# A four-layer graph network with feed-forward blocks: layer 2's combine, layer 2's projection and the bias of layer 0 rearranged

## The chip, the cores and the metric

The kernel runs on one core of a Trainium2 chip. The metric is the device time of one execution in microseconds (us); lower is better. A core has five engines that each work through their own stream of instructions in order: TensorE (PE; its weight loads are shown apart as PEld), VectorE (DVE), ScalarE (ACT), GpSimd (POOL) and SyncE (SP). The engines meet through semaphores; transfers run on 16 DMA engines.

## The reference, cut to what matters

There are 3125 nodes of 256 features and 50,000 edges. Each of four layers does `x = x + gnn(layernorm(x))` and then `x = x + ffn(layernorm(x))`. The parts that the change touches:

```python
# layer 0, graph part
norm = deg_inv_sqrt[src] * deg_inv_sqrt[dst]
out = segment_sum(h[src] * norm[:, None], dst) + b          # h = x @ W.T
return relu(out)
# layer 0, feed-forward: 8 experts, the best 2 of each row, plus one shared expert
# layer 1, graph part: msg = relu(x[src] + edge_attr), summed over dst
# layer 2, graph part: every row is projected by W_s and by W_t
proj_s, proj_t = feature @ W_s.T, feature @ W_t.T
e = leaky_relu(proj_s[src] + proj_t[dst]) @ W_attn.T        # softmax of e, then a sum
# layer 2, feed-forward: 16 experts, the best 2 of each row
y = x + sum(topk_w * (relu(x @ w1 + b1) @ w2 + b2)[chosen])
return (y - mean(y)) / sqrt(var(y) + eps) * gamma + beta
```

## The kernel before

The rows lie in on-chip memory as 25 tiles of 125 rows (`T` = 25, `PT` = 125, `D` = 256, float32). The edges are sorted by node into 415 tiles of 128 (`NTE`). Each class of the program is a stage with one method per engine (`vector`, `scalar`, `tensor`, `gpsimd`, `sync`), which writes that engine's instructions out in order by hand; there is no planner. Between stages all engines meet at a barrier (`K.meet`), 27 in all, so a stage takes as long as its slowest chain, and time gained in one stage can't be lost in the next, except through work that is moved.

In the loops, an index `i` counts iterations and work of the tile `i - n` is issued in iteration `i` ("n late"). `wait_ge(*mark.n(k))` waits for the k-th count of a mark, `then_inc` adds to it. A ring is a set of buffers that are used in turn.

**Edge sum of layer 0** (`EdgeSum`, L1135; output in `L0Out`, L1217). For each edge tile POOL gathers 128 rows (L1156, ring of 8), DVE makes a 0/1 matrix (L1175), PE multiplies, and DVE adds the product to the rows of one node tile (L1187). DVE also does one step of another sort in each iteration (`beside`), which at one iteration contains a long group of wide instructions (L405 to L425). When the sum is done, DVE alone makes four instructions per node tile: rows times 1/sqrt(degree) plus bias (L1230), relu and add to x (L1234), and the two of the statistics for the next normalization (L1238, L1242). In the meantime POOL and SP move 28 tiles of edge attributes into sorted order (`EdgeRows`: SP loads, POOL scatters, L1066). The other edge-attribute tiles are moved elsewhere, most of them beside layer 0's experts.

**Layer 0's experts** (`Moe`, `expert_*`, L1709 on): 56 expert tiles of 128 rows. For each, POOL gathers the rows (L1716), then issues three edge scatters and one source scatter, with a wait for PE's tile k-6 before the last two. PE does the two products.

**L2Project** (L2351). Per tile: DVE normalizes (L274), PE turns the tile (`transpose`, L1109), ACT copies the turned tile out (`turn`, L1116), PE multiplies by two matrices (L1122), ACT copies both products out (`stored`), DVE makes a score (L2456), and each of the two products is split into three bfloat16 parts: ACT casts the first (c=0), DVE subtracts it (L2448), ACT casts the second (c=1, L2489), DVE subtracts it, POOL casts the third (L2403). SP stores. In an iteration DVE does first the c=1 subtractions (5 late), the c=0 ones (4 late), the score (3 late) and last the normalization of tile i; ACT does c=1, c=0, `stored` and last `turn`; PE multiplies tile i-1 before it turns tile i.

**Layer 2's feed-forward** (`Moe` with layer 2): scores, grouping, 64 expert tiles, then the combine (`combine_*`, L1862 on). In the combine, per row tile: POOL gathers the two expert outputs (L1867, ring of 8), PE turns the tile's mask (L1979), ACT copies it out (L1987, two buffers), PE multiplies it by the bias matrix (L1975, two PSUM banks), ACT makes the normalized x ("base row", L1991), DVE adds the first output times its weight to the bias (L1896), adds the second (L1900), adds the base row (L2098, in `post_norm`) and takes statistics (L247, L249). On PE the product for tile t comes ahead of the turning of tile t+1. After every five tiles come a square root on ACT, five normalizations on ACT (`normal_rows`, L1935), and on DVE two wide instructions (`gained_rows`, L1946 and L1949) with statistics for the next layer; POOL adds beta to x for five tiles (`moved_rows`, L1881). The combines of layers 0 and 1 use the same code without the base rows.

Of the kernel before, what the change touches and what calls it, by code (L numbers as in the profile page):

```python
# [1134 lines left out]
class EdgeSum:  # L1135
# [4 lines left out]
    def __init__(self, K, acc, edge_rows=None, beside=None):  # L1140
        self.K, self.acc, self.edge_rows, self.beside = K, acc, edge_rows, beside
# [25 lines left out]
    def vector(self, v):  # L1167
        K, acc = self.K, self.acc
        at = Offsets(K, ENG.DVE, K.wiD, 24 * 256)
        for i in range(1, NTE + self.LAG):  # L1170
# [10 lines left out]
            if i >= self.LAG:  # L1181
# [35 lines left out]
class L0Out:  # L1217


    def __init__(self, K, acc, t_b):  # L1220
        self.K, self.acc, self.t_b = K, acc, t_b
        self.scaled, self.joined, self.counted, self.known = (K.mark(T) for _ in range(4))

    def vector(self, v):
        K = self.K
        v.wait_ge(*self.t_b)
        for i in range(T + 3):
            if i < T:
                at = self.acc[0:PT, i * D:(i + 1) * D]
                v.scalar_tensor_tensor(out=at, in0=at, scalar=K.dis[0:PT, i:i + 1], in1=K.wb[0:PT, :], op0=ALU.mult, op1=ALU.add).then_inc(*self.scaled.up)  # L1230
            if 1 <= i < T + 1:
                t = i - 1
                v.wait_ge(*self.scaled.n(t + 1))
                v.scalar_tensor_tensor(out=K.xt(t), in0=self.acc[0:PT, t * D:(t + 1) * D], scalar=0.0, in1=K.xt(t), op0=ALU.max, op1=ALU.add).then_inc(*self.joined.up)  # L1234
            if 2 <= i < T + 2:
                t = i - 2
                v.wait_ge(*self.joined.n(t + 1))
                v.bn_stats(K.st[0:PT, 6 * t:6 * t + 6], K.xt(t)).then_inc(*self.counted.up)  # L1238
            if i >= 3:
                t = i - 3  # L1240
# [5 lines left out]
class Moe:  # L1246


    def __init__(self, K, layer, E, top, F, NT, key, router, rbias, ecols, shared=False, post=None, side=None):
# [80 lines left out]
        self.y_out = K.ring(self.RY2, NT)  # L1330
        K.close()
# [3 lines left out]
        self.mkT, self.tmp = [g(128) for _ in range(2)], [g(D) for _ in range(2)]  # L1335
        self.y_in = K.ring(8, C, "gather")
        self.c_flip, self.c_turn, self.c_bias = (K.mark(T) for _ in range(3))
        self.shift, self.back = g(T), g(T)
# [6 lines left out]
        if layer == 2:  # L1345
            self.ycol = K.W(T * D)
            self.gam, self.bet = K.W(D), K.W(D)
            self.t_g, self.t_be = K.ticket(), K.ticket()
            self.c_first, self.c_base, self.c_moved, self.c_norm = K.mark(1), K.mark(T), K.mark(T // 5), K.mark(T)
# [359 lines left out]
    def expert_gpsimd(self, g):  # L1709
        K = self.K  # L1710
        for k in range(self.NT):
# [5 lines left out]
            if self.shared and k >= 2:  # L1717
# [3 lines left out]
                self.side.edges.gpsimd(g, 1)  # L1721
                self.side.source.gpsimd(g, 1)
            elif self.side and k >= 2:
                self.side.gpsimd(g, 1)

    def expert_sync(self, s):
# [3 lines left out]
        else:  # L1730
            for k in range(self.NT):
# [8 lines left out]
    def expert_vector(self, v):  # L1740
        K, NT, nh, hc, nch = self.K, self.NT, self.nh, self.hc, self.nch
        at = Offsets(K, ENG.DVE, self.wi2, (self.E - 1) * nch, 64)
        if self.narrow:
# [83 lines left out]
    def expert_scalar(self, a):  # L1827
# [4 lines left out]
        for i in range(NT + self.LS + 1):  # L1832
# [5 lines left out]
            if self.LH <= i < NT + self.LH:  # L1838
# [23 lines left out]
    def combine_gpsimd(self, g):  # L1862
        K = self.K
        for c in range(self.C):
# [4 lines left out]
            if self.layer == 2 and c >= 10 and c % 10 == 9:  # L1869
                self.moved_rows(g, c // 10 - 1)  # L1870
        if self.layer == 2:
            self.moved_rows(g, T // 5 - 1)
# [10 lines left out]
    def combine_vector(self, v):  # L1883
        K, own, top = self.K, self.K.own_v, self.top
        if self.layer == 2:
            v.scalar_tensor_tensor(out=self.shift[0:PT, :], in0=K.mv[0:PT, :].rearrange("p (t c) -> p t c", c=2)[:, :, 0], scalar=-1.0,
                                   in1=K.rs[0:PT, :], op0=ALU.mult, op1=ALU.mult).then_inc(*self.c_first.up)
        for i in range(2, T + 2):
            if i >= 2:
                t = i - 2  # L1890
                tp = self.tmp[t % 2][0:PT, :]
                bias = K.bank[2 + t % 2][0:PT, 0:D]
                v.wait_ge(*self.c_bias.n(t + 1))
                v.wait_ge(*self.y_in.n(top * t))
                if top == 2:
# [4 lines left out]
                    v.scalar_tensor_tensor(out=tp, in0=self.yr[(2 * t + 1) % self.RY][0:PT, :], scalar=self.wB[0:PT, t:t + 1], in1=tp,  # L1900
# [65 lines left out]
    def combine_tensor(self, p):  # L1966
        K, E = self.K, self.E
        p.wait_ge(*self.t_b2)
        for i in range(T + 1):
            if i >= 1:  # L1970
                t = i - 1
                p.wait_ge(*self.c_turn.n(t + 1))
                if t >= 2:
                    p.wait_ge(*self.c_row.n(self.top * (t - 1)))
                p.matmul(K.bank[2 + t % 2][0:PT, 0:D], self.mkT[t % 2][0:E, 0:PT], self.b2[0:E, :], start=True, stop=True).then_inc(*self.c_bias.up)  # L1975
# [5 lines left out]
    def combine_scalar(self, a):  # L1981
        K, E = self.K, self.E
        for t in range(T):
            a.wait_ge(*self.c_flip.n(t + 1))
            if t >= 2:
                a.wait_ge(*self.c_bias.n(t - 1))
            a.activation(self.mkT[t % 2][0:E, 0:PT], K.bank[t % 2][0:E, 0:PT], ACT.Copy).then_inc(*self.c_turn.up)  # L1987
            if self.layer == 2:
                if t == 0:
                    a.wait_ge(*self.c_first.n(1))  # L1990
                a.activation(self.ycol[0:PT, t * D:(t + 1) * D], K.xt(t), ACT.Identity, scale=K.rs[0:PT, t:t + 1],  # L1991
                             bias=self.shift[0:PT, t:t + 1]).then_inc(*self.c_base.up)
# [4 lines left out]
        if self.layer in (0, 2):  # L1997
            self.five_roots(a, T // 5 - 1)
            self.normal_rows(a, T // 5 - 1)

# [8 lines left out]
    def sync(self, s):  # L2009
# [12 lines left out]
        if self.layer == 2:  # L2022
            load(s, self.t_g, self.gam, self.K.a["L2f_gam"])
            load(s, self.t_be, self.bet, self.K.a["L2f_bet"])
# [70 lines left out]
def post_norm(K, v, moe, t, tp):  # L2095
    o = moe.ycol[0:PT, t * D:(t + 1) * D]
    v.wait_ge(*moe.c_base.n(t + 1))
    v.tensor_tensor(o, o, tp, ALU.add).then_inc(*K.own_v.up)  # L2098
    v.wait_ge(*K.own_v.all)
# [251 lines left out]
class L2Project(Project):  # L2351


    RT, RS = 6, 6
# [50 lines left out]
    def sync(self, s):  # L2405
# [4 lines left out]
        for i in range(T + 3):  # L2410
# [3 lines left out]
            if i >= 3:  # L2414
                t = i - 3
# [10 lines left out]
    def vector(self, v):  # L2426
# [13 lines left out]
        for i in range(T + 6):  # L2440
            for c, late in ((1, 5), (0, 4)):
# [8 lines left out]
            if 3 <= i < T + 3:  # L2450
                t = i - 3
                o = self.whole(t, 1)
                v.wait_ge(*self.stored.n(2 * t + 2))
                if t:
                    v.wait_ge(*self.score.n(t))
                v.scalar_tensor_tensor(out=self.jk2[0:PT, :], in0=o[:, 0:D], scalar=0.2, in1=self.wat[0:PT, :], op0=ALU.mult, op1=ALU.mult,  # L2456
                                       accum_out=o[:, D:DL]).then_inc(*self.score.up)
            if i < T:
                self.normalize(v, i)
# [13 lines left out]
    def scalar(self, a):  # L2473
        self.stats.scalar(a)
        a.wait_ge(*self.cleared.n(1))
        for i in range(T + 6):
            for c, late in ((1, 5), (0, 4)):
# [12 lines left out]
            if 2 <= i < T + 2:  # L2490
                t = i - 2
                a.wait_ge(*self.product.n(t + 1))
                if t >= self.RT:
                    a.wait_ge(*self.less[0].n(2 * (t - self.RT) + 2))
                    a.wait_ge(*self.tabT.n(t - self.RT))
                for m in range(2):
                    a.activation(self.whole(t, m)[:, 0:D], self.K.bank[2 + 2 * m + t % 2][0:PT, 0:D], ACT.Copy).then_inc(*self.stored.up)
            if i < T:
                self.turn(a, i)

    def tensor(self, p):
        p.wait_ge(*self.t_s)
        p.wait_ge(*self.t_t)
        for i in range(T + 1):
            if i >= 1:
# [5 lines left out]
            if i < T:  # L2511
                self.transpose(p, i)
# [1280 lines left out]
def build(nc, a, out):  # L3793
    ctx = ExitStack()
    with ctx:
# [7 lines left out]
        l0_sum = EdgeSum(K, sort.acc, beside=sort_s)  # L3803
# [304 lines left out]
```

## Time and profile before

| | |
|---|---|
| runs | 5383.89, 5395.4, 5396.68 us; median 5395.4 us |
| profiled execution | 5385.56 us, its span 5383.8 us, mean granted PE clock 0.870 |
| busy | PE 80%, PEld 53%, DVE 64%, ACT 43%, POOL 63% of the span |
| stages, by the barriers (us) | L0 edge sum and its output 295 to 863; L0 experts 1068 to 1488, combine to 1563; L1 combine 2459 to 2508; L2Project 2508 to 2616; L2 experts 3868 to 4121, combine 4121 to 4224 |

The span is the traced part of the execution. Line numbers (L1230) are those of the kernel before. "Idle" in a row is the time in which that engine waited just before the instruction, and the arrow names what released it.

### The profile page before, as it was taken

The numbers are of one execution on the slowest core, as the hardware profiler recorded it, in microseconds if no ns is written. First come the engines' busy times: TensorE is split into PE (matmuls) and PEld (weight loads), VectorE is DVE, ScalarE is ACT, GpSimd is POOL, SyncE is SP. The second block draws the span as 40 slices with busy tenths as digits, with TensorE's granted clock in tenths as the row PEclk, the third lists the DMA queues.
The fourth block names the chain that finished last, engine by engine and source line by source line (L and its number), as shares of the span: only waits on it lengthen the run. The fifth ranks groups of instructions, "written<-read, shape, count | busy, mean of one in ns | idle before, by whom it ended". The sixth has DMA issues, their size and how long they took to land. (4 is left out here: it accounts for less than half of the span.)

```text
span 5383.8 us, 88205 instructions
## 1 busy us (share of the span) xinstructions
PE 4323.1 (80%) x20038; PEld 2841.6 (53%) x20038; DVE 3468.7 (64%) x12148; ACT 2292.2 (43%) x7903; POOL 3376.3 (63%) x3669
## 2 busy tenths in 40 slices
PE   6977776999956778656799968888697588879968
PEld 4533335899923335443455546666596333336635
DVE  8977884411067776545555558888523688878885
ACT  6910552233323333322455545554243355555531
POOL 7777775676567775552577757776123377758840
PEclk8976998999957666767999989999698799999988
DMA  2443336698757775143444458988374388887700
GB/s 70 153 148 104 105 106 194 220 310 292 232 155 207 205 205 124 51 121 85 122 130 129 130 130 281 287 277 258 105 212 145 107 231 232 232 211 233 229 20 24
DMA packets 529542, 916.62 MB, mean 170 GB/s; under 512 B 97061, under 2 KB 379636, under 8 KB 520596
## 3 DMA queue, kind: packets, MB, share of 16 engines
q0 software_dynamic: 154432, 449.76, 30.1%
q1 hardware_dynamic: 337954, 352.88, 21.0%
q10 hardware_dynamic: 36658, 108.34, 6.4%
q8 instruction: 190, 3.11, 0.2%
q14 instruction: 308, 2.52, 0.2%
HBM read 741.02 MB, written 169.60 MB: 169 GB/s over the span
## 5 line engine op out<-in xcount | busy, mean ns | idle before, releaser
L1156 POOL DMA_INDIRECT small<-tabA,idxD x830 | 804.2, 969 | 264.3 <-issue 146.3
L1212 PE MATMUL bank<-small 128*125 128x256 f32 x1660 | 732.4, 553 | 289.7 <-DVE small L1175 178.2
L1212 PEld LDWEIGHTS bank<-small 128*125 128x125 f32 x1660 | 334.6, 250 | 683.6 <-issue 374.0
L3192 POOL DMA_INDIRECT small<-tabC,idxD x415 | 407.8, 983 | 185.8 <-DVEq L202 59.7
L2930 POOL DMA_INDIRECT big<-tabB,idxD x415 | 399.5, 963 | 171.2 <-issue 88.7
L1066 POOL DMA_INDIRECT eaS<-edge,rowE x391 | 392.8, 1005 | 163.5 <-issue 114.1
L2656 POOL DMA_INDIRECT big<-tabT,edge x415 | 403.2, 972 | 128.7 <-issue 105.4
L1761 DVE COPY small<-bank 128x256 f32<-128x256 f32 x176 | 74.8, 425 | 625.3 <-PE bank L1818 605.9
L1187 DVE TENSOR_TENSOR big<-big,bank 125x256 f32 x830 | 346.8, 418 | 146.1 <-PE bank L1212 128.9
L3270 PE MATMUL bank<-big,cst 128*125 128x512 f32 x830 | 425.0, 593 | 0.5 <-ACT big L3257 0.5
L1716 POOL DMA_INDIRECT small<-tabA,small x176 | 168.1, 955 | 366.2 <-PE bank L1794 189.1
L3256 ACT ACTIVATE big<-cst,small 128x128 f32<-128x128 f32 x830 | 287.1, 394 | 231.7 <-DMA small<-tabC,idxD 229.7
L1807 PE MATMUL bank<-small,big 128*128 128x128 f32 x3040 | 379.4, 280 | 4.6 <-issue 4.1
L1818 PE MATMUL bank<-big 128*128 x1520 | 364.3, 385 | 16.4 <-issue 11.3
L1807 PEld LDWEIGHTS bank<-small,big 128*128 128x128 f32 x3040 | 365.0, 197 | 5.5 <-issue 4.5
L1201 ACT ACTIVATE small<-small 128x256 f32<-128x256 f32 x415 | 172.9, 417 | 372.7 <-DVE small L1180 372.7
L951 ACT ACTIVATE small<-small,big 128x128 f16<-128x128 f16 x448 | 155.4, 394 | 384.2 <-DVE small L940 382.4
L1847 ACT ACTIVATE big<-bank,small 128x128 f32<-128x128 f32 (+1 forms) x760 | 220.8, 367 | 228.1 <-PE bank L1807 222.9
L1818 PEld LDWEIGHTS bank<-big 128*128 128x128 f32 x1520 | 278.9, 193 | 49.0 <-issue 18.6
L2676 DVE SCALAR_TENSOR_TENSOR small<-bank,big 128x256 f32<-128x256 f32 x415 | 163.4, 422 | 218.7 <-PE bank L2754 218.0
L3351 POOL TENSOR_TENSOR big<-big 128x256 f32<-128x256 f32 x415 | 240.2, 617 | 85.0 <-ACT big L3423 84.1
L2519 PE MATMUL bank<-big,small 125*128 x1245 | 212.7, 279 | 89.7 <-issue 35.5
(534 smaller groups left out, 10887.5 us busy)
## 6 DMA issues: line engine op xcount, KB each, us to landing
big<-in_L_w ACTq DMA_DIRECT2D x56, 1024.0 KB
small<-eaS SPq DMA_DIRECT2D x415, 128.0 KB
eaS<-small SPq DMA_DIRECT2D x415, 128.0 KB, 3.4
big<-eaS SPq DMA_DIRECT2D x415, 128.0 KB, 3.6
edge<-in_ea SPq DMA_DIRECT2D x390, 128.0 KB
big<-in_L2f_w ACTq DMA_DIRECT2D x64, 512.0 KB
big<-rowsD SPq DMA_DIRECT2D x104, 256.0 KB, 4.3
ytab<-small SPq DMA_DIRECT2D x120, 128.0 KB
```

The costliest lines, as they stand in the source:

```text
L1066: g.indirect_dma_start(out=K.eaS, out_offset=bass.IndirectOffsetOnAxis(ap=self.rowE[:, c:c + 1], axis=0), in_=self.buf[c % self.NB], in_of ...
L1156: g.indirect_dma_start(out=self.gb[k % self.RG], out_offset=None, in_=K.tabA, in_offset=row_index(K.idxD, k)).then_inc(*self.got.up(k))
L1187: v.tensor_tensor(rows, rows, K.bank[k % 4][0:PT, 0:D], ALU.add).then_inc(*self.added.up)
L1212: p.matmul(self.K.bank[k % 4][0:PT, 0:D], self.oh[k % self.RO][:, 0:PT], self.gb[k % self.RG], start=True, stop=True).then_inc(*self.summe ...
L1807: m = p.matmul(self.hidden(k, hf)[:, j * 128:j * 128 + 128], w1[:, c * F + f * 128:c * F + f * 128 + 128], xT[:, c, :], start=(c == 0), st ...
L1818: m = p.matmul(K.bank[6 + k % 2][:, 0:D], self.hT[k % self.RT][:, f * 128:(f + 1) * 128], K.big[:, bass.ds(where + f * D, D)], start=(f == ...
L2656: g.indirect_dma_start(out=self.rows(k)[:, 0, :], out_offset=None, in_=K.tabT, in_offset=row_index(K.idxS, k)).then_inc(*self.got.up(k))
L2930: g.indirect_dma_start(out=self.gb[k % self.RB], out_offset=None, in_=K.tabB, in_offset=row_index(K.idxD, k)).then_inc(*self.got.up(k))
L3192: g.indirect_dma_start(out=self.gb[k % self.RG], out_offset=None, in_=K.tabC, in_offset=row_index(K.idxD, k)).then_inc(*self.got.up(k))
L3256: a.activation(self.diagonals(k, h, 1), K.ident, ACT.Copy, scale=gb[:, D + h:D + h + 1])
L3270: p.matmul(b, K.ones[:, 0:PT], self.dg[k % self.RD], start=False, stop=True).then_inc(*self.field.up)
L3351: g.tensor_tensor(rows, rows, self.pr.EX[:, 4 * k:4 * k + 4].unsqueeze(2).broadcast_to([128, 4, 64]), ALU.mult).then_inc(*self.weighted.up)
```

## The change

- **Layer 0's bias.** The sum gets the output stage as `out`. In the iterations of the first 25 edge tiles DVE also adds the bias divided by 1/sqrt(degree) to one node tile each (`base`). After the sum ACT does relu with that scale, DVE adds to x and takes the statistics. The 28 edge tiles go from this stage to layer 0's experts, where each odd expert tile now has four instead of three.
- **L2Project.** The order in each iteration is now: DVE normalize (tile i), score (3 late), c=0 (5 late), c=1 (7 late); ACT `turn`, `stored`, c=0 (4 late), c=1 (6 late); PE turns tile i before it multiplies tile i-1. Rings of 7 and 8 instead of 6 and 6. SP stores the second table 5 instead of 3 late.
- **Layer 2's feed-forward.** The base rows are made by ACT in the expert stage (one in every second expert tile), POOL's five additions of beta are issued there too, and the loads of gamma and beta and the small DVE instruction for the shift are moved to the start of that stage. In the combine, PE adds the base row to the bias product (a product with the identity that accumulates), so that DVE's addition L2098 goes. Masks and PSUM banks are four deep, in all three combines.

```diff
@@ EdgeSum.vector
+                if self.out and 1 <= k < T + 1:
+                    v.wait_ge(*self.out.based.n(k))
                 v.tensor_tensor(rows, rows, K.bank[k % 4][0:PT, 0:D], ALU.add).then_inc(*self.added.up)
+                if self.out and k < T:
+                    self.out.base(v, k, self.added.n(k + 1))
@@ L0Out
+    def base(self, v, t, added):
+        ...
+        v.scalar_tensor_tensor(out=self.rows(t), in0=K.wb[0:PT, :], scalar=self.root[0:PT, t:t + 1], in1=self.rows(t),
+                               op0=ALU.mult, op1=ALU.add).then_inc(*self.based.up)
+    def scalar(self, a, added):
+        ...
+            a.activation(self.rows(t), self.rows(t), ACT.Relu, scale=K.dis[0:PT, t:t + 1]).then_inc(*self.scaled.up)
     def vector(self, v):
-                v.scalar_tensor_tensor(out=at, in0=at, scalar=K.dis[0:PT, i:i + 1], in1=K.wb[0:PT, :], ...)
-                v.scalar_tensor_tensor(out=K.xt(t), in0=self.acc[...], scalar=0.0, in1=K.xt(t), op0=ALU.max, op1=ALU.add)
+                v.wait_ge(*self.scaled.n(i + 1))
+                v.tensor_tensor(K.xt(i), K.xt(i), self.rows(i), ALU.add).then_inc(*self.joined.up)
@@ Moe.expert_gpsimd
-                self.side.edges.gpsimd(g, 1)
+                self.side.edges.gpsimd(g, 1 + k % 2)
+            if self.layer == 2 and k % 8 == 7 and 23 <= k < 63:
+                self.moved_rows(g, k // 8 - 2)
@@ Moe.expert_scalar
+            if self.layer == 2 and i % 2 == 0 and 4 <= i < 2 * T + 4:
+                self.base_rows(a, i // 2 - 2)
@@ Moe.combine_vector
-                bias = K.bank[2 + t % 2][0:PT, 0:D]
+                bias = K.bank[2 + t % 4][0:PT, 0:D]
@@ Moe.combine_tensor
-                if t >= 2:
-                    p.wait_ge(*self.c_row.n(self.top * (t - 1)))
-                p.matmul(..., self.mkT[t % 2][0:E, 0:PT], self.b2[0:E, :], start=True, stop=True)
+                if t >= 4:
+                    p.wait_ge(*self.c_row.n(self.top * (t - 3)))
+                if self.layer == 2:
+                    p.wait_ge(*self.c_base.n(t + 1))
+                    p.matmul(K.bank[2 + t % 4][0:PT, 0:D], K.ident[0:PT, 0:PT], self.ycol[0:PT, t * D:(t + 1) * D], start=True, stop=False)
+                p.matmul(..., self.mkT[t % 4][0:E, 0:PT], self.b2[0:E, :], start=(self.layer != 2), stop=True)
@@ post_norm
-    v.tensor_tensor(o, o, tp, ALU.add).then_inc(*K.own_v.up)
@@ L2Project
-    RT, RS = 6, 6
+    RT, RS = 7, 8
@@ L2Project.vector, now in this order in one iteration
+            if i < T:
+                self.normalize(v, i)
+            if 3 <= i < T + 3:      # the score of tile i - 3
+            for c, late in ((0, 5), (1, 7)):
@@ L2Project.scalar, now in this order
+            # turn(i); stored(i - 2); then
+            for c, late in ((0, 4), (1, 6)):
@@ L2Project.tensor
+            if i < T:
+                self.transpose(p, i)
             if i >= 1:
                 ...
                 self.multiply(p, t, self.mats, D)
-            if i < T:
-                self.transpose(p, i)
@@ build
-        l0_sum = EdgeSum(K, sort.acc, beside=sort_s)
+        l0_sum = EdgeSum(K, sort.acc, beside=sort_s, out=l0_out)
-                 side=SideWork(edges, (0, 3, 0), source, (0, 1, 0)))
+                 side=SideWork(edges, (0, 4, 0), source, (0, 1, 0)))
+            l0_out.scalar(a, l0_sum.added)
-            edges.gpsimd(g, 28)
-            edges.sync(s, 28)
```

## Rows read from the trace of the kernel before

**Rows 1.** Windows: length, busy (count) PE PEld DVE ACT POOL, clock, DMA, GB/s.
```profile
834.00:863.50 29.50, 0.00 (x0) 0.00 (x0) 29.12 (x102) 0.22 (x1) 22.68 (x22) 0.56 0.57 184
...
2528.20:2602.50 74.30, 48.45 (x201) 32.39 (x200) 49.53 (x138) 42.91 (x140) 21.30 (x40) 1.00 0.29 85
...
4121.00:4224.00 103.00, 37.40 (x75) 14.34 (x75) 88.71 (x196) 33.92 (x81) 65.14 (x55) 0.50 0.23 67
...
2459.00:2508.00 49.00, 38.37 (x75) 14.79 (x75) 36.08 (x100) 6.64 (x25) 24.99 (x25) 0.50 0.23 67
```

**Rows 2.** Timeline (start us, length us), output loop of layer 0, DVE.
```profile
838.27 0.45 DVE L1230 SCALAR_TENSOR_TENSOR big<-big,dis,wb 125x256 f32<-125x256 f32 x1
...
838.64 0.42 DVE L1234 SCALAR_TENSOR_TENSOR X<-big,X 125x256 f32<-125x256 f32 x1
```

**Rows 3.** Timeline of the edge sum of layer 0, DVE and POOL.
```profile
315.76 0.46 DVE L409 CAST big<-big 128x391 f32<-128x391 int32 x1
...
320.65 0.37 DVE L423 CAST big<-big 128x391 f16<-128x391 f32 x1
...
343.00 0.95 POOL L1156 DMA_INDIRECT small<-tabA,idxD  x1 [0.30 <-PE bank L1212]
```

**Rows 4.** Timeline, one period of the loop of L2Project.
```profile
2553.92 0.41 DVE L274 TENSOR_SCALAR small<-X,mv,rs 125x256 f32<-125x256 f32 x1
...
2554.85 0.38 ACT L1116 ACTIVATE small<-bank 128x250 f32<-128x250 f32 x1 [1.60 <-PE bank L1110]
...
2555.57 0.76 DVE L2448 TENSOR_TENSOR small<-small,big 125x256 f32<-125x256 f32 x2 [1.24 <-ACT big L2489]
...
2557.66 0.40 DVE L274 TENSOR_SCALAR small<-X,mv,rs 125x256 f32<-125x256 f32 x1
```

**Rows 5.** Source lines in L2Project: min/median/max ns of each instruction.
```profile
L2403 POOL CAST big<-small x50: 400/532/592, 2529.9 to 2613.6; 125x256 bf16<-125x256 f32 x25, 125x257 bf16<-125x257 f32 x25
...
L2448 DVE TENSOR_TENSOR small<-big x50: 420/615/622, 2526.7 to 2611.8; 125x256 f32<-125x256 f32 x25, 125x257 f32<-125x257 f32 x25
```

**Rows 6.** Window of layer 0's experts; timeline of layer 2's, ACT.
```profile
1100.00:1140.00 40.00, 40.00 (x276) 37.37 (x275) 6.55 (x30) 13.75 (x47) 29.80 (x32) 1.00 0.95 314
...
4003.55 0.38 ACT L1837 ACTIVATE small<-bank 128x256 f32<-128x256 f32 x1 [0.72 <-PE bank L1794]
```

**Rows 7.** Groups of layer 2's combine: busy us, mean ns | idle.
```profile
L1900 DVE SCALAR_TENSOR_TENSOR small<-small 125x256 f32<-125x256 f32 x25 | 26.5, 1060 | 5.0 <-DMA small<-ytab,small 4.4
...
L1881 POOL TENSOR_TENSOR X<-X,big 125x1280 f32<-125x1280 f32 x5 | 14.5, 2891 | 5.1 <-ACT big L1991 5.0
...
L1935 ACT ACTIVATE big<-big,small,rs 125x256 f32<-125x256 f32 x25 | 12.8, 588 | 16.7 <-DVE small L1923 16.7
```

**Rows 8.** Timeline of layer 2's combine, DVE.
```profile
4124.05 0.48 DVE L1896 SCALAR_TENSOR_TENSOR small<-small,bank 125x256 f32<-125x256 f32 x1 [2.97 <-DMA small<-ytab,small]
...
4166.80 0.46 DVE L1896 SCALAR_TENSOR_TENSOR small<-small,bank 125x256 f32<-125x256 f32 x1
...
4167.82 0.42 DVE L2098 TENSOR_TENSOR big<-big,small 125x256 f32<-125x256 f32 x1
...
4168.84 0.46 DVE L1896 SCALAR_TENSOR_TENSOR small<-small,bank 125x256 f32<-125x256 f32 x1
...
4170.90 1.46 DVE L1946 TENSOR_TENSOR big<-big 125x1280 f32<-125x1280 f32 x1
...
4176.11 0.45 DVE L1896 SCALAR_TENSOR_TENSOR small<-small,bank 125x256 f32<-125x256 f32 x1
...
4210.42 1.46 DVE L1946 TENSOR_TENSOR big<-big 125x1280 f32<-125x1280 f32 x1
```

**Rows 9.** Timeline of layer 1's combine, PE.
```profile
2480.09 0.39 PE L1979 MATMUL bank<-cst,small 125*32 125x125 f32 x1
...
2480.84 1.21 PE L1975 MATMUL bank<-small 32*125 32x256 f32 x2 [0.35 <-ACT small L1987]
...
2481.98 0.39 PE L1979 MATMUL bank<-cst,small 125*32 125x125 f32 x1
```

More of the change, by code:

```diff
@@ L1330, in __init__ @@
         self.y_out = K.ring(self.RY2, NT)
+        if layer == 2:
+            self.ycol, self.shift = K.W(T * D), g(T)
+            self.gam, self.bet = K.W(D), K.W(D)
+            self.t_g, self.t_be = K.ticket(), K.ticket()
+            self.c_first, self.c_base, self.c_moved = K.mark(1, keep=True), K.mark(T, keep=True), K.mark(T // 5, keep=True)
         K.close()
@@ L1984, in combine_scalar @@
             a.wait_ge(*self.c_flip.n(t + 1))
[L1985 to L1992, printed above, removed]
+            if t >= 4:
+                a.wait_ge(*self.c_bias.n(t - 3))
+            a.activation(self.mkT[t % 4][0:E, 0:PT], K.bank[t % 2][0:E, 0:PT], ACT.Copy).then_inc(*self.c_turn.up)
             if self.layer in (0, 2) and t % 5 == 1 and t > 5:
@@ L1999, in combine_scalar, with base_rows @@
             self.normal_rows(a, T // 5 - 1)
+    def base_rows(self, a, t):
+        K = self.K
+        if t == 0:
+            a.wait_ge(*self.c_first.n(1))
+        a.activation(self.ycol[0:PT, t * D:(t + 1) * D], K.xt(t), ACT.Identity, scale=K.rs[0:PT, t:t + 1],
+                     bias=self.shift[0:PT, t:t + 1]).then_inc(*self.c_base.up)
     def five_roots(self, a, q):
@@ L2409, in sync @@
         load(s, self.t_a, self.wat, a["L2_wa"])
-        for i in range(T + 3):
+        for i in range(T + 5):
             if i < T:
@@ L2439, in vector @@
         self.stats.vector(v)
-        for i in range(T + 6):
-            for c, late in ((1, 5), (0, 4)):
+        for i in range(T + 7):
+            if i < T:
+                self.normalize(v, i)
+            if 3 <= i < T + 3:
+                t = i - 3
+                o = self.whole(t, 1)
+                v.wait_ge(*self.stored.n(2 * t + 2))
+                if t:
+                    v.wait_ge(*self.score.n(t))
+                v.scalar_tensor_tensor(out=self.jk2[0:PT, :], in0=o[:, 0:D], scalar=0.2, in1=self.wat[0:PT, :], op0=ALU.mult, op1=ALU.mult,
+                                       accum_out=o[:, D:DL]).then_inc(*self.score.up)
+            for c, late in ((0, 5), (1, 7)):
                 if late <= i < T + late:
@@ L2475, in scalar @@
         a.wait_ge(*self.cleared.n(1))
-        for i in range(T + 6):
-            for c, late in ((1, 5), (0, 4)):
+        for i in range(T + 7):
+            if i < T:
+                self.turn(a, i)
+            if 2 <= i < T + 2:
+                t = i - 2
+                a.wait_ge(*self.product.n(t + 1))
+                if t >= self.RT:
+                    a.wait_ge(*self.less[0].n(2 * (t - self.RT) + 2))
+                    a.wait_ge(*self.tabT.n(t - self.RT))
+                for m in range(2):
+                    a.activation(self.whole(t, m)[:, 0:D], self.K.bank[2 + 2 * m + t % 2][0:PT, 0:D], ACT.Copy).then_inc(*self.stored.up)
+            for c, late in ((0, 4), (1, 6)):
                 if late <= i < T + late:
@@ L2489, in scalar @@
                         a.activation(self.third(t, m, c), self.rest(t, m) if c else self.whole(t, m), ACT.Copy).then_inc(*self.part[c].up)
[L2490 to L2499, printed above, removed]
     def tensor(self, p):
```

80 lines of the change are left out of this document (35 added, 45 removed).

## The prediction, written before the changed kernel was run

> **What bounds the kernel now.** The stages meet at barriers, so I read each touched stage by itself: first the windows, to see which engine is full; then the timeline of one period, to see which wait closes it; then the groups by line for prices. [rows 1] give four stages. The output loop of layer 0 is DVE's alone: 29.12 us busy of 29.50, ACT 0.22. In L2Project no engine is full: 74.30 us hold PE 48.45, DVE 49.53, ACT 42.91, POOL 21.30. So its period is a chain. [rows 4] show it: DVE normalizes at 2553.92, ACT copies the turned tile at 2554.85 as the last thing of its iteration, then casts, DVE waits 1.24 us for a cast and subtracts at 2555.57, and normalizes again at 2557.66. That is 3.74 us per tile. In layer 2's combine DVE is busy 88.71 of 103.00 us, at a PE clock of 0.50. The combine of layer 1 shows what PE alone can bound: [rows 9], one turn at 2480.09, the bias product at 2480.84, the next turn at 2481.98, so 1.89 us per tile, since each product waits for ACT's copy of the turn before it.
>
> **L0's bias: -8.8 us, +1 for its cover.** Per node tile the instruction L1230 goes; in [rows 2] it starts at 838.27 and the next at 838.64, 0.37 us. Relu goes to ACT, which was idle, so DVE has three instructions a tile where it had four: 25 x 0.37 = 9.25, less an estimated 0.45 us in which DVE waits for ACT's first tile: -8.8. The 28 scatters go too, but POOL (22.68 us busy) wasn't last.
> The bias is now added in the sum, 25 more DVE instructions of 0.45 us [rows 2]. Their cover is the gather: POOL issues one per 0.95 + 0.30 = 1.25 us [rows 3], and an iteration of DVE with the extra instruction is estimated at about that. The one stretch without cover is the block from 315.76 to 320.65 + 0.37, 5.2 us [rows 3], through which the ring of 8 gathers must last. Cost between 0 and 25 x 0.45 = 11.3 us if nothing is hidden; I take +1, near the hidden end, since DVE was waiting for gathers.
>
> **Edge tiles beside L0's experts: 0.** 28 more scatters of 1.25 us [rows 3] on POOL: an expert tile takes 5.5 issues instead of 5, 6.9 us (7.5 in odd tiles), and PE's tile is 420 us / 58 = 7.2 us. SP has 28 more loads. PE was busy 40.00 of 40.00 us while the transfers were at a share of 0.95 [rows 6]. So POOL's addition lies beside PE. Bounds: 0, and 28 x 1.25 = 35 us if every added issue were late; I take 0, as PE was full even at the highest share.
>
> **L2Project: -23 us.** ACT turns first, DVE normalizes first, and every later step has at least one iteration between its producer and its reader, so the chain of [rows 4] is cut. Next comes the fullest engine. Per tile (19.8 periods in 74.30 us, [rows 1]): PE 2.44, DVE 2.50, ACT 2.16. DVE's 2.50 includes about 0.4 of waiting beside POOL: its first-part subtractions take 0.615 us against a least of 0.420 [rows 5]. I take 2.6 us as the new period: 19.8 x (3.74 - 2.6) = 22.6. The front of the loop gains an estimated 3 to 4 us, since the turns no longer queue behind products; the tail has one iteration more (T + 7 for T + 6), -2.6 to -3.5. Sum -23. Bounds: 2.44 gives -26; if all subtractions and casts excluded each other, DVE's 2.1 without waiting plus two casts of 0.40 [rows 5], 2.9, gives -17.
> The row first: beside POOL's cast DVE's subtraction grows from 0.420 to 0.615 us [rows 5], less than a whole cast. The Trainium skill, "SBUF — State Buffer", section "Who interferes with whom", says that a DVE instruction with two SBUF inputs and a GpSimd instruction that reads SBUF contend for a shared port, and that the one who comes second is blocked for the whole instruction. By that rule the new order, in which both engines are busier, goes to 2.9 us a tile and -17; by the row it is 2.6 and -23.
>
> **Layer 2's experts: 0.** ACT makes 25 base rows of about 0.588 us (the like activation L1935, [rows 7]), one in every second tile, where it waited 0.72 us before its next copy [rows 6]. POOL's five additions of 2.891 us [rows 7] stand behind gathers that run ahead of PE. If the cover is gone: 25 x 0.588 = 15 us for ACT, 14 for POOL. A wait is added on POOL (five base rows done), with the next gathers queued behind it and PE behind those; the last such wait comes some three tiles before the base row can be there, which about six gathers ahead cover. I take 0.
>
> **Layer 2's combine: -12 us.** Removed from DVE: L2098, pitch about 0.46 us [rows 8], and the waiting beside POOL's additions: L1900 takes 1060 ns in the mean, like L1896 it would take 0.48, 25 x 0.58 = 14.5 us, the same as the 14.5 us of L1881 [rows 7]. Model of before: DVE starts at 4124.05; ten tiles at the gathers' 2 x 1.25 = 2.5 us; fifteen at 4168.84 - 4166.80 = 2.04; 14.5 of waiting; three blocks of 4176.11 - 4170.90 = 5.2 [rows 8]: 4209.7. The trace has the end of the last tile at 4210.42.
> After, DVE's tile is 2.04 - 0.46 = 1.58: 4124.05 + 25 + 23.7 + 15.6 = 4188.4, -22. But PE gets longer. Its chain of 1.89 us (turn, ACT's copy, product, [rows 9]) is serial whatever the depth of the masks, because the product of tile t stands ahead of the turn of t+1. The identity product is added to it: like the bias product, 2481.98 - 2480.84 = 1.14 us: 3.03 a tile, 25 x 3.03 = 75.8 from about 4122, + 1.6 of DVE: 4199; against 4210.4 that is -11 to -12. ACT's five normalizations (5 x 0.588 = 2.9 us) lie beside PE's two products and turn (2.7 us). At the full clock PE's part would halve, the chain falls to about 1.7, and DVE's -22 holds. [rows 1] have 0.50 in both combines, also with PE busy 38.37 of 49.00 us, so I take the half clock: -12. Bounds -8 (ACT's blocks late by 1 us each as well) and -22. Layer 1's combine stays on its chain, layer 0's on its gathers (2.5 a tile): 0.
>
> **Sum.** -8.8 + 1 + 0 - 23 + 0 - 12 = -43 us. Against the profiled 5385.56 us: 5343. That execution is at the low end of the runs, 10 us under their median of 5395.4, against which it is 5352. I predict **5348**.
>
> **Rivals.**
> - *The projection stays bound otherwise* (port, or another handoff): a period of 2.9 to 3.3 us gives -17 to -9 there, in all -37 to -29: 5353 to 5361. For: the rows of the cast and the subtraction. Against: a subtraction grows by 0.2, not 0.4 [rows 5].
> - *PE's clock rises in the combine*, as the added product uses 125 rows of the array where the bias product used 16: -22 there, in all -53: 5338. For: PE at 1.00 in L2Project with 48.45 of 74.30 us busy; against: 0.50 in both combines [rows 1].
> - *L0 gives nothing*, as the 25 additions come on the path of the sum: in all -34, 5357.
> - *Slower*: layer 0's experts. The transfers already take a share of 0.95 in places [rows 6]; with 28 more tiles loaded and scattered they saturate, gathers and weights come late, PE idles and its clock falls from 1.00 to the 0.50 of the other rows, so that a tile of 7.2 us takes 14.5. Six such tiles eat the 43 us; ten make it +30, 5420. It decides from the point at which the share reaches 1. Against: at 0.95 PE had no idle time at all.
>
> **How the numbers follow.** Forecast 0.50, projection otherwise bound 0.20, clock 0.17, L0 nothing 0.09, slower 0.04. The range goes from 5326 (-57, the far ends of projection and combine together, against the lowest run, 5383.89) to 5372 (-24 against the median: two of the rivals on the weak side at once). About 0.3%, 16 us, is what a measurement of this kernel can tell from no change: all cases but the last are faster by more unless two of them meet, so faster 0.92, same 0.05, slower 0.03.
>
> **What would show it.** L0: DVE's pitch in the output loop at 0.75 us, and the sum's end not later than 835. Projection: the period at 2.6 us, no wait over 0.3 us of DVE for ACT; 2.9 with long subtractions is the port. Combine: bias products 3.0 us apart at clock 0.50, L1900 at 0.48 everywhere. Experts of both layers: stage lengths of 420 and 253 us. Wrong it would be if one of the expert stages grows by more than 10 us, or if the projection keeps a period over 3.3.

## The result, and the profile after

The changed kernel takes 5339.99 us in the median of four runs (5330.41 to 5349.28) against 5389.65 for the kernel before (5379.27 to 5396.68): ratio 0.9912, 95% interval 0.9899 to 0.9925. By that ratio it is 47 us less, give or take 7; the two medians lie 50 apart. Forecast was 5348, in a range from 5326 to 5372. The profiled execution took 5330.41 us, with a span of 5328.6.

Since stages end at barriers, the profile can be cut by them: a stage's length is the time between the last engine's release from one barrier and from the next. All profiles of this study are cut so here (us; "before" and "after" are the two kernels, the rest are the experiments below; all 28 stages were compared; these five are the ones that moved or that a forecast was about).

| kernel | L0 sum, output | L0 experts | L1 combine | L2Project | L2 combine |
|---|---|---|---|---|---|
| before | 568.4 | 419.7 | 49.0 | 108.2 | 103.1 |
| after | 562.9 | 418.3 | 48.3 | 76.1 | 91.0 |
| project_only | 568.2 | 418.6 | 48.2 | 76.5 | 103.2 |
| bias_only | 562.8 | 418.0 | 48.3 | 108.2 | 103.3 |
| project_pe_order_back | 562.4 | 419.1 | 49.0 | 103.0 | 92.1 |
| third_cast_writes_only | 561.3 | 418.7 | 49.0 | 72.7 | 92.2 |
| no_identity | 562.2 | 419.5 | 48.9 | 76.7 | 89.4 |
| beta_back | 562.1 | 419.5 | 48.9 | 76.4 | 103.4 |
| edges_back | 562.1 | 419.4 | 49.0 | 76.5 | 92.2 |
| flip_first | 561.8 | 419.2 | 39.8 | 76.6 | 88.2 |
| rows_later | 561.8 | 419.5 | 49.0 | 76.8 | 90.9 |
| flip_two_base_later | 565.2 | 419.5 | 40.2 | 75.6 | 88.2 |
| three_edits | 560.6 | 419.4 | 40.3 | 76.9 | 81.7 |
| three_no_identity | 561.8 | 419.3 | 39.8 | 75.7 | 89.6 |

A stage of 50 to 100 us that an experiment doesn't touch agrees within about 1.5 us, so this table reads effects that the whole time, which scatters by 20 us, does not. From before to after: -5.5 in L0's sum, -32.1 in L2Project, -12.1 in L2's combine, together -50; the other stages add up to -5, none of them by over 3.5, which is their scatter.

Windows of the changed kernel (columns as in [rows 1]): the middle of L2Project, L2's combine, the stretch of L0's experts that [rows 6] show, and L1's combine.

```profile
2515.00:2565.00 50.00, 47.20 (x224) 36.01 (x222) 47.28 (x147) 46.14 (x153) 18.00 (x38) 1.00 0.45 130
...
4076.20:4167.20 91.00, 65.45 (x125) 26.37 (x125) 65.08 (x170) 21.47 (x57) 50.63 (x50) 0.51 0.25 73
...
1100.00:1140.00 40.00, 40.00 (x281) 37.53 (x280) 5.66 (x26) 15.58 (x53) 30.55 (x32) 1.00 0.94 312
...
2452.40:2500.60 48.20, 37.57 (x75) 14.50 (x75) 36.02 (x100) 6.63 (x25) 24.88 (x25) 0.52 0.24 69
```

DVE, PE and ACT are now all nearly full in L2Project (47.28, 47.20 and 46.14 of 50.00 us). In L2's combine DVE is busy 65.08 of 91.00 us and PE 65.45: no engine is full, so a chain binds it. L0's experts stand as before.

One period of L2Project after (start, length; against [rows 4]):

```profile
2536.80 0.48 DVE L274 TENSOR_SCALAR small<-X,mv,rs 125x256 f32<-125x256 f32 x1
...
2537.21 0.61 DVE L2477 SCALAR_TENSOR_TENSOR big<-big 125x256 f32<-125x256 f32 x1
...
2537.34 0.33 PE L1109 MATMUL bank<-cst,small 125*128 125x125 f32 x1
...
2537.75 0.75 DVE L2486 TENSOR_TENSOR small<-big 125x256 f32<-125x256 f32 x2
...
2538.42 0.75 DVE L2486 TENSOR_TENSOR small<-small,big 125x256 f32<-125x256 f32 x2
...
2539.09 0.48 DVE L274 TENSOR_SCALAR small<-X,mv,rs 125x256 f32<-125x256 f32 x1
```

The period is 2539.09 - 2536.80 = 2.29 us, and DVE doesn't wait in it: 0.41 + 0.54 + 0.67 + 0.67 from start to start. The first subtractions are back at 0.75 us for two, where one took 0.615 in the median [rows 5]; the score has grown to 0.61 and the normalization to 0.48.

PE, ACT and DVE in L2's combine after:

```profile
4112.02 1.22 PE L2005 MATMUL bank<-big,cst 125*125 125x256 f32 x2 [0.35 <-ACT small L2018]
...
4113.17 1.21 PE L2006 MATMUL bank<-small 16*125 16x256 f32 x2
...
4114.31 0.38 PE L2010 MATMUL bank<-cst,small 125*16 125x125 f32 x1
...
4115.04 1.22 PE L2005 MATMUL bank<-big,cst 125*125 125x256 f32 x2 [0.36 <-ACT small L2018]
...
4115.76 2.56 ACT L1963 ACTIVATE big<-big,small,rs 125x256 f32<-125x256 f32 x5 [0.77 <-DVE small L1951]
4116.19 1.21 PE L2006 MATMUL bank<-small 16*125 16x256 f32 x2
...
4118.23 0.25 ACT L2018 ACTIVATE small<-bank 16x125 f32<-16x125 f32 x1
...
4120.92 0.48 DVE L1923 SCALAR_TENSOR_TENSOR small<-small,bank 125x256 f32<-125x256 f32 x1 [1.76 <-PE bank L2006]
...
4122.52 1.46 DVE L1974 TENSOR_TENSOR big<-big 125x1280 f32<-125x1280 f32 x1
```

The identity product (L2005) comes every 4115.04 - 4112.02 = 3.02 us. But once in five tiles ACT's five normalizations (4115.76, 2.56 us) stand before the copy of the next mask (4118.23), and DVE waits 1.76 us at 4120.92 for the product that needs it. The output loop of layer 0 has a pitch of 0.73 us where DVE's four instructions had 1.12:

```profile
851.76 0.39 DVE L1256 TENSOR_TENSOR X<-X,big 125x256 f32<-125x256 f32 x1
...
852.49 0.39 DVE L1256 TENSOR_TENSOR X<-X,big 125x256 f32<-125x256 f32 x1
```

The 1.12 of before is the distance from 838.27 in [rows 2] to the next start of the same line:

```profile
839.39 0.45 DVE L1230 SCALAR_TENSOR_TENSOR big<-big,dis,wb 125x256 f32<-125x256 f32 x1
```

### The profile page after: what moved, and what is told of

Read it like the earlier page. It is cut to its first block and busy times, and to the rows that moved or that the text cites. A ratio compares the mean times of both kernels' runs of the same rounds, so it can differ in the third digit from the quotient of the medians.

```text
span 5328.6 us, 88271 instructions
## 1 busy us (share of the span) xinstructions
PE 4351.0 (82%) x20088; PEld 2850.7 (53%) x20088; DVE 3451.3 (65%) x12124; ACT 2298.5 (43%) x7928; POOL 3379.0 (63%) x3669
## 5 line engine op out<-in xcount | busy, mean ns | idle before, releaser
L1216 PE MATMUL bank<-small 128*125 128x256 f32 x1660 | 748.4, 563 | 282.1 <-DVE small L1175 175.4
```

The source lines that it names most:

```text
L1216: p.matmul(self.K.bank[k % 4][0:PT, 0:D], self.oh[k % self.RO][:, 0:PT], self.gb[k % self.RG], start=True, stop=True).then_inc(*self.summe ...
```

## The experiments

**project_only and bias_only: two parts by themselves.** The class `L2Project`, or the classes `EdgeSum` and `L0Out` with their calls, put into the kernel before; the 28 edge tiles stay.

> The kernel before with L2Project's new order alone. Theory: the changed kernel's stage took 75.9 us where it was 108.2 before, because its period fell from 3.74 to 2.29 us; that belongs to the order alone, so here the stage takes 75 to 77 us, the period is 2.29, and no other stage changes by over 2 us: in all -32 against before. Rival: part of the 32 us comes from elsewhere (layer 1's combine and the source scatter end earlier): then the stage takes 80 us or more.

> The kernel before with the bias added in the sum and ACT's relu, but with the 28 edge tiles left in this stage. Theory: the 25 additions delay the sum by 3 to 4 us (gathers in the changed kernel lost 4.6 us from the first to the 400th), the output loop gains 9.2, and POOL and SP (end of the scatters before: 852.8 and 854.2) aren't last: the stage takes 563 us, 5 to 6 less than before (568.4), as in the changed kernel. Rival 1: the moved edge tiles were needed for it, and the stage ends with SP at about 566 or more. Rival 2: the additions cost nothing and the delay came from elsewhere: 560.

Measured: L2Project 76.5 us, the whole 5344.82; L0's stage 562.8, the whole 5385.17 (one run each). The stages are as the theory had them; the whole of `project_only` is 42 us below the median of before and not 32, which is within the scatter of single runs. -31.7 belongs to L2Project's own changes (order, rings, stores). The bias gains 5.6 net with or without the moved edge tiles.

**edges_back: the edge tiles.**

```diff
-                self.side.edges.gpsimd(g, 1 + k % 2)
+                self.side.edges.gpsimd(g, 1)
...
             l0_sum.gpsimd(g)
+            edges.gpsimd(g, 28)
...
```

> The changed kernel with the 28 edge tiles back behind layer 0's sum, three instead of three or four beside each expert tile. Theory: both places hide them. Layer 0's stage stays at 562 (POOL ends some 24 us behind its last gather at 533, SP 2 us later: 559, just before DVE's end), the experts at 418 to 420. Rival 1: with the shorter output loop the scatters are last and the stage takes 565 or more. Rival 2: the experts carry them at a price, and get 3 us or more shorter here.

Measured: 562.1 and 419.4 us. Neither rival: the move is worth nothing, and costs nothing. SP is last here, 1 us behind DVE, so with a still shorter output loop it would count.

**project_pe_order_back: PE's order in the projection.**

```diff
-            if i < T:
-                self.transpose(p, i)
             if i >= 1:
                 ...
                 self.multiply(p, t, self.mats, D)
+            if i < T:
+                self.transpose(p, i)
```

> The changed kernel with PE multiplying tile i-1 before it turns tile i in L2Project, as before; DVE's and ACT's order stay new. Theory: the turn of tile i then stands behind a product of 1.89 us that waits for the copy of the turn before it, a chain of copy 0.4, product 1.9, turn 0.4 and handoffs, 2.8 to 3.0 us a tile: stage 88 to 92 for 76. Rival: DVE's and ACT's order alone cut the chain, DVE still binds: period 2.3, stage 76 to 78.

Measured: 103.0 us. The direction is the theory's, the size isn't: PE and ACT in this kernel,

```profile
2535.88 1.96 PE L1121 MATMUL bank<-small 128*125 128x256 f32 x8 [1.11 <-ACT big L2514]
...
2537.68 0.27 PE L1109 MATMUL bank<-cst,small 125*128 125x125 f32 x1
...
2538.10 0.38 ACT L1116 ACTIVATE small<-bank 128x250 f32<-128x250 f32 x1 [1.15 <-PE bank L1110]
...
2538.38 0.66 ACT L2514 ACTIVATE big<-bank 125x256 f32<-125x256 f32 x2
...
2539.17 0.67 PE L1121 MATMUL bank<-small 128*125 128x256 f32 x2 [1.11 <-ACT big L2514]
```

show a period of 2539.17 - 2535.88 = 3.29: the product waits also for the two copies `stored` (2538.38), which free its PSUM bank and now stand behind the turn's copy on ACT. So with PE's old order the new order of DVE and ACT is worth 5 us of the 32; PE's turn ahead of the product, on top of it, brings the other 27. What PE's order would bring by itself in the kernel before was not run.

**third_cast_writes_only: what POOL's cast costs DVE.** The third part of the split is left out, POOL fills the same elements.

```diff
-                g.tensor_copy(self.third(t, m, 2), self.rest(t, m)).then_inc(*self.part[2].up)
+                g.memset(self.third(t, m, 2), 0.0).then_inc(*self.part[2].up)
```

> The changed kernel with POOL's third cast in L2Project replaced by a fill of the same elements: POOL writes as before and reads nothing (the third part of the split is left out, so later values differ a little). In the changed kernel DVE is full at a period of 2.29 us, and two of its instructions are longer than before: the score 0.61 for 0.41, the normalization 0.48 for 0.40. Theory: that is waiting for a read port shared with POOL's cast (the Trainium skill, SBUF — State Buffer, Who interferes with whom), so here the score takes 0.41 and the normalization 0.40 to 0.41, DVE needs 2.0 us a tile, PE's 2.16 binds, and the period is 2.16 to 2.2 (stage 73 to 75 for 76.1). Rival 1: the lengthening comes from POOL's writes or from ACT's many reads: it stays, period 2.29. Rival 2: the period is PE's chain and not DVE's sum: the score gets shorter, the period stays 2.29.

```profile
2535.38 0.65 POOL L2431 MEMSET big<- 125x256 bf16 x2 [1.55 <-DVE small L2486]
...
2535.58 0.60 DVE L274 TENSOR_SCALAR small<-X,mv,rs 125x256 f32<-125x256 f32 x1
...
2536.10 0.41 DVE L2477 SCALAR_TENSOR_TENSOR big<-big 125x256 f32<-125x256 f32 x1
...
2537.78 0.60 DVE L274 TENSOR_SCALAR small<-X,mv,rs 125x256 f32<-125x256 f32 x1
```

Measured: the score is at 0.41, as the theory had it, but the normalization grew to 0.60, which neither the theory nor a rival had whole. The period is 2537.78 - 2535.58 = 2.20, the stage 72.7. In both kernels the 8 of 25 normalizations that no instruction of POOL overlaps take 0.41; the other 17 take 0.48 beside the casts and 0.60 beside the fills. So POOL's reads held up the score, which has two inputs in SBUF; POOL's writes hold up the normalization, which has one. The Trainium skill ("SBUF — State Buffer", "Who interferes with whom") has a place for both: two SBUF inputs contend with a GpSimd instruction that reads, and `tensor_scalar` can, where its operands allow it, enter modes that use both port pairs and so contend as well. The trace agrees with the first; that the normalization ran in such a mode no run shows.

**no_identity: who binds the combine?**

```diff
-                    p.matmul(K.bank[2 + t % 4][0:PT, 0:D], K.ident[0:PT, 0:PT], self.ycol[...], start=True, stop=False)
...
 def post_norm(K, v, moe, t, tp):
+    v.tensor_tensor(o, o, tp, ALU.add).then_inc(*K.own_v.up)
...
```

> The changed kernel with DVE's addition of the base row back in layer 2's combine, and without PE's identity product; base rows and POOL's additions stay in the expert stage. Theory: the combine (91.0 us) is bound by PE's chain of 3.02 us a tile, and the identity product is 1.14 of it. Without it the chain is 1.88 and DVE binds: 2.04 a tile, ten tiles at the gathers' 2.5, three blocks of 5.2. The sum is 25 + 15 x 2.04 + 15.6 from 4.0 us behind the start of the stage, plus 14 of tail: 88 to 89 us, 2 to 3 us shorter than with the identity. Rival: the removed addition is worth its 25 x 0.46 = 11.5 us, and the combine takes 102 us.

Measured: 89.4. In the changed kernel the removal of DVE's addition, paid for by PE, gains nothing.

**beta_back: POOL's additions back in the combine.**

```diff
 def expert_gpsimd(self, g):
...
-            if self.layer == 2 and k % 8 == 7 and 23 <= k < 63:
-                self.moved_rows(g, k // 8 - 2)
 def combine_gpsimd(self, g):
...
+            if self.layer == 2 and c >= 10 and c % 10 == 9:
+                self.moved_rows(g, c // 10 - 1)
+        if self.layer == 2:
+            self.moved_rows(g, T // 5 - 1)
```

> The changed kernel with POOL's five additions of beta (2.89 us each) back in layer 2's combine. DVE's second addition would again be held up, 14.5 us in all. Theory: the combine is bound by PE's chain with ACT's block (15.55 us per five tiles), DVE has 2.4 us of slack in five tiles, so each addition costs 0.5 to 1 us in the middle and up to 3 in the tail: 93 to 96 us for 91.0. Rival: all 14.5 us come back: 105.

Measured: 103.4, the rival. The groups of DVE in this kernel's combine and in the changed one's say where:

```profile
L1929 DVE SCALAR_TENSOR_TENSOR big<-small 125x256 f32<-125x256 f32 x25 | 15.2, 606 | 1.7 <-DMA small<-ytab,small 0.9
L1953 DVE SCALAR_TENSOR_TENSOR small<-mv,rs 125x5 f32<-125x5 f32 x5 | 12.0, 2406 | 0.2
```

```profile
L1927 DVE SCALAR_TENSOR_TENSOR big<-small 125x256 f32<-125x256 f32 x25 | 12.2, 487 | 4.0 <-DMA small<-ytab,small 3.3
...
L1951 DVE SCALAR_TENSOR_TENSOR small<-mv,rs 125x5 f32<-125x5 f32 x5 | 0.9, 172 | 0.2
```

The instruction on 125 x 5 elements (the shift, L1951 after, L1953 here) takes 2406 ns in the mean instead of 172. The mean mixes two kinds: two of the five take 0.17 us as before, the other three 3.24, 2.97 and 5.48. Those met POOL's additions of 2.89 us and ended 0.03 us behind them, the last behind two in a row:

```profile
4115.05 3.24 DVE L1953 SCALAR_TENSOR_TENSOR small<-mv,rs 125x5 f32<-125x5 f32 x1
...
4115.36 2.90 POOL L1913 TENSOR_TENSOR X<-X,big 125x1280 f32<-125x1280 f32 x1
...
4151.70 5.71 POOL L1913 TENSOR_TENSOR X<-X,big 125x1280 f32<-125x1280 f32 x2
...
4151.97 5.48 DVE L1953 SCALAR_TENSOR_TENSOR small<-mv,rs 125x5 f32<-125x5 f32 x1
```

In all DVE is held up 15.2 - 12.2 + 12.0 - 0.9 = 14.1 us, and the combine grew by 12.4. The slack that I had counted on did not exist, since ACT's normalizations wait for just this shift. So while POOL's additions stand in the combine, the identity product, the moved base rows and the depth of four gain nothing; taking the additions out brings the whole -12.1. That is read from taking single edits back; no run moves the additions alone.

**flip_first, rows_later, flip_two_base_later, three_edits, three_no_identity: the chain.** `flip_first`: PE turns the mask of tile t+1 ahead of the products of tile t. `flip_two...`: two tiles ahead. `rows_later`: ACT's normalizations behind the mask of tile 4 of a group instead of tile 3. `flip_two_base_later` also moves the additions of the bias to later iterations of the sum. `three_edits` has two tiles ahead, the later rows and a still later bias; `three_no_identity` is the same without the identity product.

```diff
 def combine_tensor(self, p):                      # flip_first; two ahead: t = i - 2
+            if i < T:
+                p.transpose(K.bank[i % 2][0:E, 0:PT], self.mk[...], K.ident[0:PT, 0:PT]).then_inc(*self.c_flip.up)
             if i >= 1:
                 ...
-            if i < T:
-                p.transpose(...)
 def combine_scalar(self, a):                      # rows_later
-            if self.layer in (0, 2) and t % 5 == 3 and t > 5:
+            if self.layer in (0, 2) and t % 5 == 4 and t > 5:
 def vector(self, v):                              # EdgeSum: base later (flip_two_base_later; three_edits)
-                if self.out and k < T:
+                if self.out and 40 <= k < 40 + 2 * T and k % 2 == 0:     # three_edits: 215 <= k < 215 + 4 * T, k % 4 == 3
```

> The changed kernel, with PE turning the mask of tile t+1 ahead of the two products of tile t in all three combines. Theory: ACT's copy of the turned mask then lies beside the products; layer 2's period falls from 3.02 us to PE's own 0.38 + 1.14 + 1.14 = 2.66 (combine 91.0 to 82 to 84), layer 1's from 1.89 to 1.53 (48.3 to 39 to 42), layer 0's stays on its gathers (73.8): in all 14 to 18 us less than the changed kernel, ratio to before about 0.988. Rival 1: DVE's blocks and the gathers bind before PE does: layer 2 gains 4 or less. Rival 2: the order on PE doesn't matter, since the masks are four deep: no change.

> The changed kernel with two edits. First: PE turns masks two tiles ahead of the products in the three combines. With one ahead layer 1's combine went from 48.3 to 39.8, layer 2's only from 91.0 to 88.2, since ACT's five normalizations (2.6 us) stand before the copy of the next mask and PE waits: 15.5 us per five tiles. Theory: with two ahead PE's own 2.66 a tile is left, 13.3 per five tiles, 82 to 85 us; rival: gathers (2.5 a tile) with DVE's blocks hold it at 87 or more. Second: the bias is added to node tiles in every second iteration from the 40th on, behind the long block of the other sort. Theory: the 3.6 us by which the additions delayed the sum go, layer 0's stage 559 to 560 for 562.5; rival: each addition delays the sum wherever it stands, 562. In all 5310 to 5316 where the changed kernel has 5340 in the median of its runs, ratio to before about 0.986.

> The changed kernel with ACT's five normalizations in the combines of layers 0 and 2 issued one tile later, behind the mask of the tile that ends a group of five; PE's order unchanged. In the runs so far layer 2's combine keeps 15.5 us per five tiles whether PE's chain is 3.02 or 2.66 us a tile. Theory: two limits lie beside each other, PE's chain (5 x 3.02 = 15.1) and a loop: DVE's shift behind tile 11, ACT's five normalizations 2.6, the mask of tile 14, PE's two products 2.3, DVE's tile 14, its block 5.2, tiles 15 and 16: 15.5. Here only the loop goes, 15.1 is left: 89 to 90 us for 91.0. Rival: the loop alone binds, and without it the period is DVE's 13.1: 84.

> The changed kernel with masks turned two tiles ahead, ACT's normalizations one tile later, and the bias added in every fourth iteration of the sum from the 215th on. Theory: in layer 2's combine both limits go, the fullest of PE 13.3, DVE 13.1 and POOL's gathers 12.5 per five tiles is left: 82 to 84 us (91.0, and 88.2 with the flips ahead alone); rival: 88 again. In the sum the gathers pace the iterations at 1.25 us only from about the 210th on (62.6 us per 50; 66.5 from the 60th to the 110th), so that the additions are hidden there: last gather 529 to 530 behind the start, stage 558 to 560; rival: the additions cost their 3 us anywhere, 562. Layer 1's combine 40. In all about 20 us below the changed kernel's 5340, ratio to before 0.984.

> The three edits, but with DVE's addition of the base row back and without PE's identity product. In the changed kernel's own order the identity product was worth nothing (89.4 without it, 91.0 with it). Theory: it pays once PE's chain and ACT's loop are cut: DVE needs 5 x 2.04 + 5.2 = 15.4 per five tiles without it and 13.1 to 13.3 with it, 2.1 to 2.3 in each of three groups: layer 2's combine takes 6 to 8 us more than with the three edits. Rival: still no difference.

Measured for layer 1's combine: 39.8, as the theory had it; PE's products there come every 1.47 us (2472.74 - 2471.27):

```profile
2471.27 1.21 PE L2010 MATMUL bank<-small 32*125 32x256 f32 x2
...
2472.74 1.21 PE L2010 MATMUL bank<-small 32*125 32x256 f32 x2
```

For layer 2's: 88.2 with one ahead and 88.2 with two (the rivals' numbers, both times), 90.9 with the rows later alone, but 81.7 with both edits. The distance between DVE's blocks tells why. It is 15.5 us in the changed kernel; `flip_first`, then `rows_later`:

```profile
4108.94 1.46 DVE L1974 TENSOR_TENSOR big<-big 125x1280 f32<-125x1280 f32 x1
...
4124.46 1.46 DVE L1974 TENSOR_TENSOR big<-big 125x1280 f32<-125x1280 f32 x1
...
4115.22 1.47 DVE L1974 TENSOR_TENSOR big<-big 125x1280 f32<-125x1280 f32 x1
...
4130.32 1.46 DVE L1974 TENSOR_TENSOR big<-big 125x1280 f32<-125x1280 f32 x1
```

The flips leave it at 4124.46 - 4108.94 = 15.52 (their 2.8 us lie ahead of the first block), the later rows make it 4130.32 - 4115.22 = 15.10. So there are two limits one beside the other: PE's chain (5 x 3.02 = 15.1 us per five tiles) and a loop over ACT's block (DVE's shift, ACT's five normalizations, the mask, PE's products, DVE's tile and its block: 15.5). Cutting one leaves the other. With both cut, DVE's block comes every 4131.26 - 4117.88 = 13.4 us:

```profile
4117.88 1.46 DVE L1974 TENSOR_TENSOR big<-big 125x1280 f32<-125x1280 f32 x1
...
4131.26 1.46 DVE L1974 TENSOR_TENSOR big<-big 125x1280 f32<-125x1280 f32 x1
...
4076.50:4158.20 81.70, 58.73 (x125) 25.30 (x125) 64.20 (x170) 20.91 (x56) 49.66 (x50) 0.50 0.28 81
```

Then the identity product pays: without it the combine takes 89.6, 7.9 more, and the blocks are 15.7 apart.

Layer 0's sum tells on the additions of the bias by the start of the 415th gather behind the start of the stage: 529.1 and 529.4 us without them (two kernels), 531.9 to 533.6 with them in the first 25 iterations (nine), 535.9 in every second from the 40th on, 531.3 and 532.5 in every fourth from the 215th on. From the 40th on was the worst place, against the theory. From the 58th iteration on, 25 iterations carry a scan of the other sort (L429), and DVE waits 0.4 us over all of them. Twelve of the additions fell there, each of which makes an iteration 392.47 - 390.56 = 1.91 us instead of 393.86 - 392.47 = 1.39 (`flip_two_base_later`):

```profile
390.56 0.97 DVE L429 TENSOR_TENSOR_SCAN big<-big 128x391 f16<-128x391 f16 x1
...
392.47 0.97 DVE L429 TENSOR_TENSOR_SCAN big<-big 128x391 f16<-128x391 f16 x1
...
393.86 0.97 DVE L429 TENSOR_TENSOR_SCAN big<-big 128x391 f16<-128x391 f16 x1
```

From the 215th on the additions still cost 2 to 3 us, at most 1 less than in the first 25 iterations and hardly clear of the scatter: over their stretch the gathers come every 1.27 us instead of 1.25.

`three_edits` beats both kernels: 5318.59 us in the median of four (5310.17 to 5324.55), ratio to before 0.9866 (0.9848 to 0.9885). `flip_first` has 0.9876 (0.9857 to 0.9896), `flip_two_base_later` 0.9897 (0.9876 to 0.9919); these three intervals overlap, and their order rests on the stages.

## Why the prediction was right, point by point

- **L0's bias** (-8.8 + 1, measured -5.5 here, -5.5 to -7.1 over the nine kernels). The output loop came as reckoned: pitch 0.73 for 0.75. The cover was overrated: the sum ends 2.7 to 4.6 us later, not 1. I took the hidden end of the range because DVE waited for gathers. With the extra instruction its iteration is 1.18 us (312.90 - 311.72) against the gathers' 1.25 ([rows 3]), which leaves 0.07 an iteration to make up for the 5 us block. The gathers fall behind between the 24th and the 58th, where they come every 1.33 us instead of 1.25. That the block is the reason is argued; additions far behind it, from the 215th on, cost nearly as much.

```profile
311.72 0.42 DVE L1189 TENSOR_TENSOR big<-big,bank 125x256 f32 x1
...
312.90 0.42 DVE L1189 TENSOR_TENSOR big<-big,bank 125x256 f32 x1
```

- **Edge tiles beside the experts** (0): 419.4 with and without. The slower rival found no ground: with the tiles in place PE is busy 40.00 of 40.00 at a transfer share of 0.94.
- **L2Project** (-23, measured -32.1). The mechanism held, the term was mis-sized. The new period is 2.29, not 2.6, below the lower bound of 2.44, which was PE's busy time in the old order; in the new order PE's is 47.20 / 50.00 x 2.29 = 2.16. A busy time per tile from a loop that waits was no floor. The held-up time per tile shrank from about 0.4 to 0.27 (score 0.20, normalization 0.07), because the casts now meet other instructions; the 2.9 that I had worked out from the rule was too high. 19.8 x (3.74 - 2.29) = 28.7; the other 3.4 us are front and tail, which I had at about nothing. And the step "ACT turns first, DVE normalizes first" left out PE: without PE's new order 5 of the 32 are left.
- **L2's experts** (0): 252.4 before, 251.1 after.
- **L2's combine** (-12, measured -12.1). PE's 3.02 us at a clock of 0.51 was forecast as 3.03 at 0.50. But that ACT's normalizations "lie beside PE's two products" was wrong: they close a loop that binds, at 15.5 us per five tiles where PE's chain has 15.1. That the sum came out so near is partly luck: only one of the two limits was in it, its own terms give -11 (4199 against 4210.4), and three other kernels with the same combine measured -10.9. The clock rival did not come: 0.51. DVE's -22, the bound in the forecast for a full clock, was reached by `three_edits` at half clock: 103.1 - 81.7 = 21.4.
- **The sum**: -43 forecast for the profiled execution, -50 in the touched stages; 9 too little in the projection, 2 too much in L0; the two misses partly cancel. Two small sums were 1 us off: by their own terms the rival without L0's gain is -35 and not -34, the far end of the range -56 and not -57.

## What to carry to other kernels

Where two in-order engines hand work back and forth, issue the step that the other engine waits for ahead of the long step, on every engine of the ring; rotating only some of them left 27 of 32 us. A chain cut once may leave a loop of the same length beside it: before you give up an edit that "gains nothing", look for the second limit and cut both. Keep wide POOL instructions out of stretches where DVE makes the small values that another engine waits for.

## What the runs showed of the hardware

A DVE instruction on 125 x 5 elements, 0.17 us by itself, took 3.24, 2.97 and 5.48 us where it met one or two of POOL's additions of 125 x 1280 elements (2.89 us each), in `beta_back`: each time it ended 0.03 us behind the addition, so that its own small size was no protection. PE's granted clock stayed at 0.51, about the lower of its two levels (1.2 of 2.4 GHz), in `flip_first` in layer 1's combine with PE busy 36.11 of 39.80 us, products of 32 rows, and was 1.00 in L2Project of the changed kernel with 47.20 of 50.00, products of 128; no run tells apart what set it:

```profile
2444.20:2484.00 39.80, 36.11 (x75) 14.91 (x75) 34.09 (x100) 6.53 (x25) 27.83 (x25) 0.51 0.29 83
```
